# Nine semaphores for nine gathers: a sliding window of five in place of batches of three

**Trace summary.** One profiled execution on the slowest core, in us unless ns is written; L12 is line 12 of the kernel. 1 busy time (PEld: TensorE's weight loads), 2 busy tenths in 40 slices (PEclk: granted clock), 3 DMA queues, 4 the chain that ended last, 5 costly groups with the idle time before them and its releaser, 6 DMA issues.

```text
span 1773.1 us, 23228 instructions
## 1 busy us (share of the span) xinstructions
PE 1214.7 (69%) x5362; PEld 931.5 (53%) x5362; DVE 1290.6 (73%) x6912; ACT 764.8 (43%) x1507; POOL 1151.7 (65%) x1206
## 2 busy tenths in 40 slices
PE   2667777676777787667765367777777777777765
PEld 1344444444444444445445356666666666666654
DVE  3567788887888888788798546766666766666675
ACT  2968677766677676676641111111111111111111
POOL 1226666666666666666677477777777777777773
PEclk9788777777787777777775556565655666565665
DMA  9989999999999999999922122222222222222221
GB/s 296 413 289 392 398 377 363 376 359 362 338 363 361 362 366 345 352 359 373 332 66 66 49 55 57 64 63 63 63 64 63 64 63 64 64 65 65 63 64 41
DMA packets 122263, 372.41 MB, mean 210 GB/s; under 512 B 34577, under 2 KB 67858, under 8 KB 89362
## 3 DMA queue, kind: packets, MB, share of 16 engines
q1 hardware_dynamic: 75458, 289.83, 43.6%
q0 software_dynamic: 38464, 81.08, 16.4%
q10 hardware_dynamic: 8208, 0.03, 0.3%
HBM read 358.12 MB, written 12.72 MB: 209 GB/s over the span
## 4 chain that ended last, share of the span: by engine, by line
DMA 33%; POOL 31%; issue 14%; DVE 13%; PE 5%; ACT 2%; SPq 1%; POOLq 0%; DVEq 0%; ACTq 0%
DMA arena<-table,arena 32%; POOL arena L612 17%; POOL arena L580 13%; DVE arena L884 3%; DVE arena L1133 2%; PE psum L1403 2%; ACT arena L1184 1%; DMA table<-arena 1%; PE psum L1363 1%; DVE arena L1137 1%; SPq L446 1%; PE psum L1396 1%; DVE arena L669 1%; ACT arena L1192 1%; DVE arena L902 0%
## 5 line engine op out<-in xcount | busy, mean ns | idle before, releaser
L580 POOL DMA_INDIRECT arena<-table,arena x576 | 562.3, 976 | 309.4 <-DMA arena<-table,arena 143.9
L612 POOL DMA_INDIRECT arena<-table,arena x576 | 561.0, 974 | 184.0 <-issue 160.1
L1184 ACT ACTIVATE arena<-arena 128x2048 bf16<-128x2048 int32 x256 | 485.5, 1897 | 26.1 <-DMA arena<-in_adj_dram 26.1
L1410 PE MATMUL psum<-arena 128*128 128x131 f32 (+1 forms) x768 | 180.3, 396 | 248.3 <-DVE arena L877 248.3
L1363 PE MATMUL psum<-arena 128*128 128x512 bf16 x1024 | 319.1, 469 | 12.9 <-ACT arena L1184 12.8
L1410 PEld LDWEIGHTS psum<-arena 128*128 128x128 f32 x768 | 149.5, 283 | 261.4 <-issue 258.6
L884 DVE SCALAR_TENSOR_TENSOR arena<-arena 128x131 f32<-128x131 f32 (+1 forms) x768 | 268.0, 349 | 15.5
L1396 PE MATMUL psum<-arena 128*128 128x18 f32 x768 | 154.0, 334 | 181.4 <-DVE arena L849 181.1
L1396 PEld LDWEIGHTS psum<-arena 128*128 128x128 f32 x768 | 142.9, 273 | 213.4 <-DVE arena L849 213.0
L1133 DVE SCALAR_TENSOR_TENSOR arena<-arena 128x129 f32<-128x129 f32 x448 | 101.9, 290 | 198.4 <-DMA arena<-table,arena 198.4
L1363 PEld LDWEIGHTS psum<-arena 128*128 128x128 bf16 x1024 | 123.1, 124 | 163.6 <-issue 99.8
(11 more groups left out here) (199 smaller groups left out, 1969.0 us busy)
## 6 DMA issues: line engine op xcount, KB each, us to landing
arena<-in_adj_dram SPq DMA_DIRECT2D x256, 1024.0 KB, 7.4
arena<-table,arena POOLq DMA_INDIRECT x1152, 2.9
table<-arena POOLq DMA_DIRECT2D x32, 132.0 KB, 6.0
arena<-table SPq DMA_DIRECT2D x64, 66.0 KB, 7.9
table<-arena SPq DMA_DIRECT2D x16, 256.0 KB
arena<-table SPq DMA_DIRECT2D x64, 64.0 KB, 1.9
out_dram<-arena SPq DMA_DIRECT2D x16, 256.0 KB, 2.5
arena<-in_x_dram SPq DMA_DIRECT2D x4, 0.5 KB, 12.2
```

The costliest lines, as they stand in the source:

```text
L580: pool.indirect_dma_start(Gt[:, v % GROUP, c + 1, :], None, table0, bass.IndirectOffsetOnAxis(idx_now[:, v % GROUP, c:c + 1], 0))\
L612: pool.indirect_dma_start(Gt[:, t % GROUP, c + 1, 0:D], None, table1, bass.IndirectOffsetOnAxis(idx_now[:, t % GROUP, c:c + 1], 0))\
L1184: nc.scalar.activation(mask[:, k, q * QUARTER:(q + 1) * QUARTER], adj_sb[:, k, q, :], ACT.Relu, accum_out=sum_all[:, bass.ds(tile, 1), q:q ...
L1410: last = nc.tensor.matmul(acc_ps[k][:, 0:width], weighted[:, c, :], Gt[:, r, OWN + c, 0:width], start=(c == 0), stop=(c == CHUNKS - 1))
```

**Starting point.**

| what | value |
|---|---|
| median of three runs | 1771.29 us (1768.61 to 1774.3) |
| the profiled execution's own time | 1774.86 us |
| its span | 1773.1 us |
| VectorE busy | 1290.6 us, 73% |
| TensorE matmul busy | 1214.7 us, 69% |
| GpSimd busy | 1151.7 us, 65% |
| ScalarE busy | 764.8 us, 43% |
| gathers of layer 0 (L580), 576 | 562.3 us busy, 309.4 us idle before them |
| gathers of layer 1 (L612), 576 | 561.0 us busy, 184.0 us idle before them |
| data moved by DMA | 372.41 MB, mean 210 GB/s |

**Computes.**

```python
h = jnp.maximum(_layernorm(x), 0.0)                       # layer 0
hw = h @ W
e = leaky_relu((hw @ a1)[:, None] + (hw @ a2)[None, :], negative_slope=0.2)
attention = softmax(where(adj > 0, e, -9e15), axis=1)
x = x + elu(attention @ hw)
h = jnp.maximum(_layernorm(x), 0.0)                       # layer 1
q, k, v = h @ Wq.T + bq, h @ Wk.T + bk, h @ Wv.T + bv
scores = where(adj > 0, q @ k.T / sqrt(128), -9e15)
x = x + elu(softmax(scores, axis=-1) @ v)
```

**Modification.** The semaphores that count landed gathers are no longer one for each buffer and batch (12) but one for each of the nine places in a tile. Every gather, not every third, has a wait ahead of it, for the gather five places earlier in the sequence. VectorE waits on nine semaphores before the scores of a tile in place of three.

```diff
-BATCH = 3
-BATCHES = 3
+AHEAD = 5
...
-        rows_in = [[sem(f"rows_in{k}{n}") for n in range(BATCHES)] for k in range(GROUP)]
+        rows_in = [sem(f"rows_in{c}") for c in range(ROWS - 1)]
...
             def landed(n):
 
                 if n >= 0:
-                    tile, nth = n // BATCHES, n % BATCHES
-                    pool.wait_ge(rows_in[tile % GROUP][nth], 16 * BATCH * (tile // GROUP + 1))
+                    pool.wait_ge(rows_in[n % (ROWS - 1)], 16 * (n // (ROWS - 1) + 1))
 
             for v in range(T):
                 if v >= GROUP:
                     pool.wait_ge(summed, v - 3)
                 pool.wait_ge(idx_done, v + 1)
                 for c in range(ROWS - 1):
-                    if c % BATCH == 0:
-                        landed(BATCHES * v + c // BATCH - 2)
+                    landed((ROWS - 1) * v + c - AHEAD)
                     pool.indirect_dma_start(Gt[:, v % GROUP, c + 1, :], None, table0,
                                             bass.IndirectOffsetOnAxis(idx_now[:, v % GROUP, c:c + 1], 0))\
-                        .then_inc(rows_in[v % GROUP][c // BATCH], 16)
+                        .then_inc(rows_in[c], 16)
...
                     for c in range(ROWS - 1):
-                        if c % BATCH == 0:
-                            landed(BATCHES * (T + t) + c // BATCH - 2)
+                        landed((ROWS - 1) * (T + t) + c - AHEAD)
                         pool.indirect_dma_start(Gt[:, t % GROUP, c + 1, 0:D], None, table1,
                                                 bass.IndirectOffsetOnAxis(idx_now[:, t % GROUP, c:c + 1], 0))\
-                            .then_inc(rows_in[t % GROUP][c // BATCH], 16)
+                            .then_inc(rows_in[c], 16)
...
             def score0(u, k, r, n):
-                for batch in range(BATCHES):
-                    dve.wait_ge(rows_in[r][batch], 16 * BATCH * n)
+                for c in range(ROWS - 1):
+                    dve.wait_ge(rows_in[c], 16 * (u + 1))
                 dve.wait_ge(self_in[r], 16 * n)
...
                 def score1(u, b, k, n):
-                    for batch in range(BATCHES):
-                        dve.wait_ge(rows_in[b][batch], 16 * BATCH * n)
+                    for c in range(ROWS - 1):
+                        dve.wait_ge(rows_in[c], 16 * (T + u + 1))
                     dve.wait_ge(self_in[b], 16 * n)
```

**Forecast.** The prediction took gather landings to pace layer 0 and issue to pace layer 1. From 1771 us it took 38 for layer 0 and added 3 for layer 1's waits: about 1736 us, range 1705 to 1770.

**Effect.** New time over old: 0.9693, so faster.

The changed kernel took 1716.83 us (median of eight runs, 1713.49 to 1720.22) against 1771.73 us before (eight runs on the same chip): a ratio of 0.9693, 95% interval 0.9677 to 0.9709, so 54.9 us less. The profiled execution took 1712.29 us.

What follows compares the result with a forecast made beforehand.

Steps and rivals of the forecast that it cites:

- gathers, not the adjacency stream, paced layer 0: Layer 0: waits for unlanded gathers, 2.7 us per tile on GpSimd and 1.8 on VectorE, set the pace, not adjacency alone.
- the distance grows from four places to five and takes about 1.5 us per tile of waiting off GpSimd: Layer 0 gathers: hidden latency rises from 5.0 to 6.25 us, removing perhaps 1.5 of GpSimd's 2.7 us per tile.
- the 1.25 us is layer 1's rate less a pause between tiles: Gather spacing used for hidden latency: about 1.25 us each, from layer 1's 1.28 us without its pause between tiles.
- only 0.6 us per tile reaches the end, 38 us in all: Layer 0: a tile goes from 13.7 to 13.1 us, asking for 378 GB/s; about 38 us over 64 tiles.
- a faster pace lengthens the gathers' landings: Layer 0: with DMA engines busy 0.99 at 361 GB/s, faster issue lengthens landings, so not all the gain arrives; not sized separately.
- VectorE can give back at most its 1.8 us per tile: Layer 0: VectorE's wait for gathered rows before its scores limits its gain to 1.8 us per tile; six more waits cost.
- layer 1, paced by issue, does not change, for 0 to 5 us of added waits: Layer 1: landings fit well inside either window; added waits are already satisfied and should cost 0 to 5 us.
- The way to the other side: Layer 0 gains nothing, DMA being full; layer 1 pays 0.1 us per gather, some 40 us: about 1810 us; slower 0.10.

Runs made afterwards that it cites:

- a window of seven: The changed kernel with each gather waiting for the one seven places earlier in place of five (AHEAD = 7): 1714.67 us, ratio 0.9680 to before.

**Why the prediction was right, and what it sized too small.**

The main cause: a gather in layer 0 now waits for one that went out five places earlier, where the first of each three waited for one four places earlier. At 1.25 us from gather to gather that hides 6.25 us of landing time in place of 5.0, and gathers landed 5.7 us after issue in the median, between the two, and up to 8.2. Moving only the batch wait from the first to the second gather of a batch, with the old semaphores, gave 1714.46 us, against 1771.73 before and the same as the full change (1716.83); the nine semaphores with GpSimd's old batch rule gave 1784.56 us; a wait ahead of every gather, but for the one four places earlier, gave 1808.15 us.

- That gathers, not the adjacency stream, paced layer 0: right. Before, GpSimd lost 143.9 us to landings there, and ScalarE, once past the start, never waited for the adjacency, whose quarters landed 7.4 us after issue.
- That the distance grows from four places to five and takes about 1.5 us per tile of waiting off GpSimd: right. The wait for landings fell from 143.9 to 56.6 us, 1.4 us for each of the 64 tiles.
- That the 1.25 us is layer 1's rate less a pause between tiles: misread, without harm to the sum. GpSimd pauses 0.30 us before nearly every gather of layer 1 alike; its mean spacing is 1.28 us because some gathers take longer (0.97 us busy in the mean, 0.95 in the median).
- That only 0.6 us per tile reaches the end, 38 us in all: too small, and this is the mis-sized term. In the steady stretch a tile went from 13.7 to 12.6 us, and over layer 0 the gathers' span fell by 61.6 us, about 1.0 us per tile (0.9 by the 54.9 us between the medians). The prediction took a DMA busy share of 0.99 as nearly full and allowed 378 GB/s; it gives no other figure for the 0.6 us. The engines then moved 385 GB/s at a share of 1.01: the share could not show that 24 GB/s were left. With 385 in place of 378 the same working gives some 0.9 us per tile, 55 us in all (an estimate in hindsight). What hinted at room was that the adjacency quarters landed in 7.4 us although each is asked for eight quarters ahead of its use, as soon as its buffer is free; with the stream as the limit they take 22.5 us.
- That a faster pace lengthens the gathers' landings: not seen. With a window of seven and 386 GB/s the median was 5.8 us, against 5.7 at 361 GB/s (in each case of the gathers whose landings the view gives). The queueing fell on the adjacency loads, which SyncE issues and which go through another queue than the gathers. The Trainium skill ("DMA: Bandwidth & Descriptors", Queues, rings and completion order) says that each DMA engine takes turns between the queues that have work, packet by packet; the traces agree, since the backlog of SyncE's queue tripled its own landings (7.4 to 22.5 us with a window of five, 22.9 with seven) and left those of the gathers as they were (5.7 and 5.8 us).
- That VectorE can give back at most its 1.8 us per tile: the bound held. Its wait for gathered rows in layer 0 fell from 109.4 to 10.7 us, 1.5 us per tile.
- That layer 1, paced by issue, does not change, for 0 to 5 us of added waits: right, 735.4 and 735.1 us. A gather lands there in 2.5 us in the median and 3.7 at most, well inside either distance.
- The way to the other side, full DMA engines and 0.1 us for each added wait in layer 1: neither part came. The engines moved 385 GB/s in place of 361, and layer 1 took no longer; no run shows a cost of 0.1 us for a wait.

The forecast of 1736 us, 35 less than before, fell short of the 54.9 us measured; the range, 1705 to 1770, held it.

The gain ends where the stream begins. With a window of seven GpSimd waits for layer 0's landings 4.7 us in all and the time is 1714.67 us, no different from 1716.83. That the stream sets the pace there is read from ScalarE's waits for it (26.1 us before, 132.7 after) and from the rate, 385 GB/s with five and 386 with seven; no run lightened the stream. That the six added waits on VectorE cost nothing in layer 1, where VectorE waits for gathers in any case, is shown; in layer 0 it is not. With the old distance, nine waits on VectorE and three on GpSimd cost 14 us more than before, and which of them does is open. In the changed kernel such a cost does not show, as the kernel before with only its batch wait moved, which adds no wait, takes the same time.

**What to carry to other kernels.**

For a window on transfers, work out the distance from the youngest transfer that a wait names, times the issue interval, and compare it with the landing time under that stage's load (here 5.7 us beside the stream, 2.5 us without), not with the number that may be under way: the old rule let six be under way and hid the issue time of only four. A batch wait can be moved by one place before semaphores are added. To see whether a stream has room, look at who waits for it and how long its loads take to land; here a DMA busy share near one did not tell.

**What the runs showed of the hardware.**

A busy share of the DMA engines of 0.99 went with 361 GB/s and 1.01 with 385 GB/s, in the same stage on the same data, and in the kernel before a stretch at 0.97 (60 to 300 us) moved 368 GB/s. The share is the time that packets took; near one it said little about the rate still to be had. The landing time of the stream told more: in the three kernels that moved 343, 352 and 361 GB/s between 300 and 600 us an adjacency quarter landed in 7.4 to 8.9 us, in the three that moved 385 or 386 in 22.2 to 22.9 us. For loads from DRAM the Trainium skill ("DMA: Bandwidth & Descriptors", Bandwidth) gives about 358 GB/s for a core beside a busy neighbour and measured 425, in loads of 16 MB, with the neighbour idle; the 385 GB/s of this run, loads and gathers together with one core at work, lies between the two.
